# Last pair's outputs go to one sum array each, both arrays are read in turn; a block split waits for the last scatter

## The diff under test

The last pair adds output 0 to `y_d[0]` and output 1 to `y_d[1]` like every other pair. The reads of both arrays start when both have all additions; two tiles of `yodd` and two of `ysum` are read in turn, and one semaphore counts both. TensorE does the two matmuls of a tile one after the other. `low(1, ...)` waits for the last scatter to land instead of for the last scale of the layer norm.

```diff
-        y_l, yo_l, stored = sems("y_l", NT // 4), sems("yo_l", 2), sem("stored")
+        y_l, stored = sems("y_l", NT // 4), sem("stored")
...
         def y_landed(eng, t):
-            eng.wait_ge(y_l[t // 2 % (NT // 4)], 16 * (t // (NT // 2) + 1))
+            eng.wait_ge(y_l[t // 2 % (NT // 4)], 32 * (t // (NT // 2) + 1))
...
         def before_add(q, s):
 
-            if isinstance(q, int) and q >= LASTQ:
-                return 0, 16 * (LASTQ + 2 * (q - LASTQ) + s)
             return s, 16 * q
...
-            sp.wait_ge(added[1], 16 * LASTQ)
-            sp.wait_ge(dn3_done, 2 * (NP - U))
-            for n in range(NT // OT):
-                if n >= 2:
-                    sp.wait_ge(yo_l[n % 2], 16 * (n // 2))
-                sp.dma_start(yodd[:, n * OT:(n + 1) * OT, :],
-                             y_d[1][n * OT * P:(n + 1) * OT * P, :].rearrange("(n p) d -> p n d", p=P)).then_inc(yo_l[n % 2], 16)
-
-            sp.wait_ge(added[0], before_add(NP - 1, 1)[1] + 16)
+
+            for y in range(2):
+                sp.wait_ge(added[y], 16 * NP)
             for g in range(NT // 2):
                 if g >= NT // 4:
                     y_landed(sp, 2 * g - NT // 2)
-                sp.dma_start(ysum[:, 2 * g:2 * g + 2, :],
-                             y_d[0][2 * g * P:2 * (g + 1) * P, :].rearrange("(n p) d -> p n d", p=P)).then_inc(y_l[g % (NT // 4)], 16)
+                for y, to in ((1, yodd), (0, ysum)):
+                    sp.dma_start(to[:, 2 * g:2 * g + 2, :],
+                                 y_d[y][2 * g * P:2 * (g + 1) * P, :].rearrange("(n p) d -> p n d", p=P)).then_inc(y_l[g % (NT // 4)], 16)
...
-            for t in range(PT):
-                pe.wait_ge(yo_l[t // OT % 2], 16 * (t // OT // 2 + 1))
-                nc.tensor.matmul(PB[t][:, :], ident, yodd[:, t, :], start=True, stop=False)
-            for t in range(PT):
+            for t in (*range(PT), *range(PT, NT, 2)):
+                if t >= PT:
+                    pe.wait_ge(yn3_made, t - PT + 1)
                 y_landed(pe, t)
-                nc.tensor.matmul(PB[t][:, :], ident, ysum[:, t, :], start=False, stop=True).then_inc(sum_done, 1)
-            for t in range(PT, NT, 2):
...
+                nc.tensor.matmul(PB[t % PT][:, :], ident, yodd[:, t, :], start=True, stop=False)
+                nc.tensor.matmul(PB[t % PT][:, :], ident, ysum[:, t, :], start=False, stop=True).then_inc(sum_done, 1)
...
                     if not front and m == 3:
-                        dve.wait_ge(rstE_made, 4 * B)
+
+                        dve.wait_ge(scat1[KD - 1], 16 * B)
                         low(1, ctx_hi, 2, ctx_lo)
...
             ch.clear()
-            for n in range(2):
-                dve.wait_ge(yo_l[n], 16 * (NT // OT // 2))
             for t in range(NT + 2):
```

More of the change, by code:

```diff
@@ L364, in then @@
                 self.eng.wait_ge(self.s, self.k)
-        LASTQ = NP - 1
-        OT = NT // 8
         assert [place(q) for q in range(NP - U, NP)] == [n * WRING for n in (4, 5, 6, 0)] and NT * D == 2 * WRING
```

## What the kernel has to compute

```python
w, sel = jax.lax.top_k(probs, K)            # K = 8 of E = 64
xin = zeros((E, CAP + 1, Hd)).at[eid, slot].set(x[tok])   # CAP = 128
h = silu(einsum('ech,ehi->eci', inp, wg)) * einsum('ech,ehi->eci', inp, wu)
out = einsum('eci,eih->ech', h, wd)
g = out_pad[eid, slot] * (w * valid)[:, None]
y = zeros((T, Hd)).at[tok].add(g)           # T = 2048, Hd = 512
...
out = _layernorm(x + y)
```

## The kernel as it stood

| what | value |
|---|---|
| time, median of 3 | 777.97 us (772.74 to 779.73) |
| profiled execution: own time, span | 774.62 us, 772.7 us |
| TensorE, VectorE, ScalarE, GpSimd busy | 86%, 61%, 44%, 57% |
| chain that ended last | DMA 39%, PE 35%, issue 10%, POOL 6%, DVE 6% |
| of it, additions `y_d<-obuf,idx` | 30% |
| HBM read, written | 130.54 MB, 46.17 MB |
| reads of the two sum arrays | 16 of 512 KB, 5.4 us to landing |
| addition L1570 | x64, mean 1641 ns on GpSimd |

### Profiler output for the unedited kernel

One profiled execution on the slowest core, in us unless ns is written; L12 is line 12 of the kernel. 1 busy time (PEld: TensorE's weight loads), 2 busy tenths in 40 slices (PEclk: granted clock), 3 DMA queues, 4 the chain that ended last, 5 costly groups with the idle time before them and its releaser, 6 DMA issues.

```text
span 772.7 us, 10893 instructions
## 1 busy us (share of the span) xinstructions
PE 661.1 (86%) x3232; PEld 511.1 (66%) x3233; DVE 471.3 (61%) x1118; ACT 336.9 (44%) x492; POOL 439.2 (57%) x483
## 2 busy tenths in 40 slices
PE   4999999998837999999943999999998999999355
PEld 3778778777726888888832877767666766666122
DVE  4554445555653565565645988787777777775016
ACT  4133323242622333333330676666666666665106
POOL 2020421324460477677675388888888888888405
PEclk9999999999977999999965999999999999999689
DMA  9960220403318364344785899999999999996797
GB/s 359 370 258 1 80 86 0 164 1 127 147 56 324 109 236 132 126 143 141 249 303 169 266 327 347 338 337 343 342 343 343 342 344 341 342 320 100 151 307 277
DMA packets 80130, 175.63 MB, mean 227 GB/s; under 512 B 7624, under 2 KB 8142, under 8 KB 78544
## 3 DMA queue, kind: packets, MB, share of 16 engines
q1 hardware_dynamic: 60816, 125.78, 46.2%
q0 software_dynamic: 19264, 49.24, 23.5%
HBM read 130.54 MB, written 46.17 MB: 229 GB/s over the span
## 4 chain that ended last, share of the span: by engine, by line
DMA 39%; PE 35%; issue 10%; POOL 6%; DVE 6%; ACT 3%; POOLq 1%; SPq 1%; DVEq 0%; ACTq 0%
DMA y_d<-obuf,idx 30%; PE pb L733 13%; PE pb L608 11%; PE pb L643 3%; DMA raw<-y_d 3%; DMA raw<-wffn_h 2%; PE pb L755 2%; DMA par<-par_h 1%; PE pb L873 1%; PE pb L722 1%; POOL y_d L1570 1%; POOL rstC L1445 1%; DMA wrest<-wffn_h 1%; PE pb L749 1%; POOL xs_d L1458 1%
## 5 line engine op out<-in xcount | busy, mean ns | idle before, releaser
L608 PE MATMUL pb<-parts 128*128 128x512 f32 x576 | 138.6, 397 | 13.6 <-ACT parts L1311 10.1
L608 PEld LDWEIGHTS pb<-parts 128*128 128x128 f32 x576 | 108.4, 191 | 36.8 <-ACT parts L1311 9.7
L1570 POOL DMA_INDIRECT y_d<-obuf,idx x64 | 105.0, 1641 | 31.0 <-issue 19.4
L733 PE MATMUL pb<-parts,z_hi 128*128 x456 | 111.3, 400 | 3.5 <-issue 2.0
L733 PEld LDWEIGHTS pb<-parts,z_hi 128*128 128x128 f32 x456 | 86.0, 191 | 23.1 <-issue 5.7
L1401 ACT ACTIVATE obuf<-pb,wgt 128x512 f32<-128x512 f32 x64 | 43.5, 688 | 103.2 <-DMA y_d<-obuf,idx 73.0
L1543 POOL DMA_INDIRECT yTf<-x_d,idx x32 | 46.5, 1452 | 27.5 <-issue 16.2
L846 PE MATMUL pb<-raw,hT 128*128 128x512 f32 x108 | 52.2, 605 | 1.3 <-ACT hT L1388 1.3
L1543 POOL DMA_INDIRECT z_rawf<-x_d,idx x32 | 46.7, 1460 | 11.3 <-issue 9.4
L823 PE MATMUL pb<-parts,x_r 128*128 128x384 f32 x216 | 47.2, 340 | 0.4 <-DVE parts L1100 0.4
L889 DVE TENSOR_TENSOR parts<-raw,parts 128x2048 fp32r<-128x2048 f32 (+1 forms) x12 | 27.3, 2285 | 28.7 <-ACT parts L1311 26.1
(11 more groups left out here) (186 smaller groups left out, 1402.7 us busy)
## 6 DMA issues: line engine op xcount, KB each, us to landing
raw<-wffn_h SPq DMA_DIRECT2D x54, 768.0 KB, 16.5
raw<-wffn_h SPq DMA_DIRECT2D x27, 512.0 KB, 17.2
raw<-blocks_h SPq DMA_DIRECT2D x8, 1024.0 KB, 6.2
wrest<-wffn_h SPq DMA_DIRECT2D x32, 256.0 KB, 15.8
raw<-y_d SPq DMA_DIRECT2D x16, 512.0 KB, 5.4
gateT<-wffn_h SPq DMA_DIRECT2D x10, 768.0 KB, 19.2
xs_d<-z_rawf SPq DMA_DIRECT2D x1, 4902.0 KB, 29.4
ubuf<-xs_d SPq DMA_DIRECT2D x19, 258.0 KB, 2.7
```

The costliest lines, as they stand in the source:

```text
L608: last = nc.tensor.matmul(bank[:, :], w[wp][:, k, m * P:(m + 1) * P], parts[:, bass.ds((b % 2) * BLOCK + xp + k * S, S)], start=(n + k == ...
L733: last = nc.tensor.matmul(bank[:, :], rows[xp][:, k * P:(k + 1) * P], parts[:, bass.ds(e * BLOCK + wp + k * D, D)], start=(n + k == 0), st ...
L1570: O.indirect_dma_start(y_d[y], bass.IndirectOffsetOnAxis(idx4[:, u, s:s + 1], 0), obuf[:, u % 2, s, :], None, bounds_check=T + P - 1, oob_ ...
```

## On the chip

The kernel now needs 0.94% less time.

| | before | after |
|---|---|---|
| median of 20 executions each | 777.93 us (772.74 to 785.16) | 771.13 us (765.51 to 775.9) |
| ratio, 95% interval | | 0.9906 [0.9889, 0.9924] |
| profiled execution: own time, span | 774.62, 772.7 us | 771.20, 769.3 us |
| chain that ended last, additions | 30% | 31% |
| reads `raw<-y_d`, median to landing | 5.4 us | 9.6 us |

The change takes 0.94% off, about 7.3 us. The two profiled executions differ by only 3.4 us, because the profiled one of before was 3.3 us faster than its median.

What follows compares the result with a forecast made beforehand. The prediction took the tail to be bound by the additions, then DMA, no longer by the per-tile statistics. Scatter 1.6 plus tail 3.2 made 4.8 us off 777.97, so 773.2 us, 8 times in 10 between 766.5 and 778.5.

Steps and rivals of the forecast that it cites:

- Scatter, 1.6 us: End of the attention part: moving the VectorE split behind the last scatter cuts that scatter from 2.72 to 1.05 us.
- Tail, 3.2 us: After the last additions: pair reads start 9 us earlier but carry 8.4 MB, not 4.2; about 3 us less.
- The hidden reads were nearly free: Tail, slower case: reads once beside the additions now stand behind the last; 782 us; slower by over 1%: chance 0.08.
- The DMA binds, the statistics no longer do: Tail: 12.6 MB at 360 to 385 GB/s end at 768.5 to 770.5; the statistics alone would end near 767.

## Looking back

### Why the prediction was right, and where it missed

**The main cause.** The kernel takes 7.3 us less (ratio 0.9906) because the reads that the last layer norm waits for no longer stand behind paced reads of the second sum array. Before, SyncE kept at most two 512 KB reads in flight beside the last two additions. They moved 232 and 240 GB/s (additions included), and SyncE waited 13 us for their landings. This row is from the waits of SyncE in the kernel before (line, waited for, us in total, times, longest):

```profile
SPq L570 <- DMA raw<-y_d: 13.0, 6, 3.3
```

In that trace the last addition's packets end between 738.5 and 739.0, but the reads of the sum array, issued by the same engine, start only at 742.15. TensorE had meanwhile been idle for 8.5 us and began the sums at a granted clock of 0.51 (745 to 750 us). With this pacing taken out of the old kernel, so that all eight reads were in flight at once beside the same two additions, it took 771.34 us against 777.47 (ratio 0.9905, 0.987 to 0.994), the whole change's gain. All five variants without the pacing that still compute everything lie between 0.9905 and 0.9929; the one that keeps it, with the split alone moved, lies at 0.9975. Four of these five also have no read beside the additions. So in the changed kernel itself the share of the pacing (reads issued 3.1 to 3.7 us after the last packets) is not separated from that of additions that land sooner with no read beside them (some 3 us).

**Direction and size of the sum.** The forecast was 4.8 us less (773.2 us, range 766.5 to 778.5); the median came out at 771.13 us, inside the range and on the side forecast, with 7.3 us less against 777.93. Two terms made the sum.

**Scatter, 1.6 us: right in mechanism, its worth at the end not settled.** The forecast said that the split slows a scatter beside it. The scatter fell from 2.72 to 1.05 us, and the next stage began 1.6 us earlier (231.88 against 233.50 us). The Trainium skill (SBUF — State Buffer, "Who interferes with whom") says that a VectorE instruction with two SBUF inputs contends with a GpSimd instruction that reads SBUF. The split has two inputs in SBUF and the scatter takes its row numbers from there; these rows agree, with 1.05 us apart from the split and 2.72 us beside it. With the split put back beside the scatter in the changed kernel it took 2.72 us again. With that wait alone moved the kernel took 775.5 us against 777.33 (ratio 0.9975, 0.9952 to 0.9998), which fits 1.6 us. But the tail alone (0.9905) equals the whole (0.9906), and in the two traces the lead was down to 1.3 us at the first expert addition and to nothing by 694 us; between lies the weight stream, which moved 340 GB/s in one and 341 GB/s in the other. These ratios cannot tell 0 from 1.6 us.

**Tail, 3.2 us: the term that was too small, and its reason was wrong.** The forecast put the 9 us earlier start of the reads down to the last two additions no longer waiting for each other. Where the last addition would land it had right (near 733, measured 732.2), but not why the old reads started so late. The row it quoted, SyncE at 741.73, is an issue of the second array's own reads, and it did not ask what held that issue. With the two additions in series again but no read beside them, the reads started 10.6 us after the start of the last pair's first addition instead of 17.1, and the kernel kept a ratio of 0.9927. Freeing the additions is worth 3.3 of the 9.9 us. With the tail alone changed and the split left where it was the ratio was 0.9905, about 7.4 us, where this term had 3.2. That the two profiled executions have tails 3.4 us apart, close to the term, is luck: it does not bear out the reason.

**"The hidden reads were nearly free": wrong.** They hid 4.2 MB but held up SyncE, and through it the critical reads. They did not need to: with eight in flight the first addition took 7.2 us to the second's start, as with two, and the second some 0.8 us longer, and the kernel was 6.1 us faster all the same. The Trainium skill (DMA: Bandwidth & Descriptors, "Queues, rings and completion order") has each DMA engine take turns between its queues. The additions are on q0 and the reads on q1 in this profile, and the trace with eight in flight agrees: between 742.0 and 742.5 us 38 packets of q0 and 32 of q1 moved, while reads issued before that addition were still on their way.

**"The DMA binds, the statistics no longer do": wrong for the chain, nearly right in time.** The span of the profiled execution ended at 769.3 us, within the 768.5 to 770.5 worked out from bytes. But the chain goes through TensorE from 737.4 to 755.5 and VectorE to 762.05. The first three pairs of sum matmul records took 2.04, 1.71 and 1.42 us at a low granted clock (0.50 from 734 to 742), the rest 0.86 us each. Without one of the two matmuls of a tile the tail shrank by 1.3 us only (ratio 0.9901 against 0.9906), and then the reads' landings held the chain.

**What stays open.** Count the tail from the start of the last pair's first addition to the end. The changed kernel's is 44.3 us, 3.4 us shorter than in the trace of before (47.7), and 5.9 us shorter than the old tail in the trace with the split alone moved (50.2); the medians say 7.3. Two variants whose medians are 5 us better than the old kernel have tails as long as its own: 47.3 us with the additions in series again, 48.6 us with one array read after the other. The start of the tail varied from 721.6 to 729.3 us over the traces, in kernels that are alike up to there except for the split, and the later it was the shorter the tail tended to be (50.2 us at the first, 41.5 at the last). So the medians show what each part is worth, and no single trace shows where in the tail all of it is.

### What to carry to other kernels

When the chain shows an issuing queue just ahead of the critical transfer, look at what that queue waited for: a pacing wait on unimportant transfers delays every later issue of the same engine (here by 3.1 to 3.7 us). Before moving work out from beside a critical stage, try giving it enough transfers in flight; here one deleted wait in the old kernel, with a semaphore for each read, was worth as much as the whole restructuring. Compare medians with a part undone, not two single profiles, when the spread of one kernel is as large as the gain.

### What the runs showed that I had not expected

- Two 512 KB reads in flight beside the last two additions, additions included, moved 251 GB/s (727 to 742 us of the kernel before), eight 333 GB/s (732 to 744 us of that kernel). The first addition was no slower (7.2 and 7.3 us to the start of the second), the second by some 0.8 us.
- From its start to its landing an addition of 128 rows took about 5 us with no read beside it (4.86 and 5.25 us in the chains of two kernels), and 7.6 us beside eight reads. From the start of one to the start of the next in the same array it was 5.7 us without reads and 7.3 us beside two.
- With eight reads in flight TensorE had been idle for 3.7 us before the sums, not 8.5, and its granted clock was 1.00 instead of 0.51 in the same stretch. The rows of the kernel before, then of the one with eight reads in flight (busy us and instructions of TensorE's matmuls, its weight loads, VectorE, ScalarE and GpSimd, then granted clock, DMA share and GB/s):

```profile
745.00:750.00 5.00, 1.83 (x2) 0.83 (x3) 0.00 (x0) 0.00 (x0) 0.00 (x0) 0.51 1.03 380
```

```profile
745.00:750.00 5.00, 2.10 (x5) 1.06 (x6) 0.77 (x2) 0.00 (x0) 0.00 (x0) 1.00 1.00 363
```
